# Attention with softmax: two-bank exponentials, three banks of plain scores, turned maxima and output through ScalarE and GpSimd

### What is the reference?

```python
x  = L0_attn_x
xn = _layernorm(x)
# attention: a second layer norm with gain and bias, then 16 heads of width 8
a = layernorm(xn) * ln_g + ln_b
q, k, v = a @ Wq + bq, a @ Wk + bk, a @ Wv + bv        # each [B, T, 16, 8]
w = softmax(einsum('bnhd,bmhd->bnmh', q, k) / sqrt(8), axis=2)
y = einsum('bnmh,bmhd->bnhd', w, v).reshape(B, T, D)
# experts: w2(silu(w1 x) * w3 x) for the top 2 of 8, weighted, plus 2 shared ones
return x + y + moe(xn)
```

### What does the change do?

The plain scores have three PSUM banks in place of four. The turned scores have two slots of two banks each in place of three single banks: TensorE fills a slot with the units of two heads, and ScalarE takes the exponentials of both in one instruction of 1024 columns. The transposed maxima and the transposed output leave the ring of the plain scores and go through the ring of the turned ones, the maxima one step later in each group. ScalarE negates the maxima into the shift row and copies the output into a new tile in SBUF, o_raw. From there VectorE takes the reciprocals of the sums and GpSimd multiplies, with waits on a new semaphore, attn_done. Helpers that number the units and pick their banks are rewritten to match; where the numbers would not fit a whole turn of the ring, one unit counts for two.

```diff
-    SLOTS_S = 4
+    SLOTS_S = 3
+    SLOTS_T = 2
...
+        o_raw = sb("o_raw", [P, T], F32)
...
-        ps_t = ctx.enter_context(nc.psum_tensor("ps_t", [P, BANKS, T], F32))
+        ps_t = ctx.enter_context(nc.psum_tensor("ps_t", [P, SLOTS_T, 2, T], F32))
         ps_out = ctx.enter_context(nc.psum_tensor("ps_out", [P, T], F32))
...
-        EXTRA = {(0, 6): "vt", (1, 4): "xa", (2, 4): "q", (3, 0): "k", (3, 4): "v"}
+        EXTRA = {(0, 1): "max", (0, 5): "out", (0, 6): "vt", (1, 1): "max", (1, 4): "xa", (2, 1): "max",
+                 (2, 3): "q", (2, 5): "out", (3, 1): "max", (3, 2): "k", (3, 5): "v"}
         LEAD_KINDS = ("xa", "q", "k", "v", "vt")
+        LEAD_MAX = len(LEAD_KINDS)
         LEAD_T = 2 * len(LEAD_KINDS) - 1
-        PER_T = GROUPS * UNITS + len(EXTRA)
+        PER_T = GROUPS * STEPS + len(EXTRA) + 1
+        SKIP_T = (GROUPS - 1, STEPS - 1)
+        SKIPS_S = ((1, UNITS - 1), (3, UNITS - 1))
+        PER_S = GROUPS * UNITS + len(SKIPS_S)
         LEAD_S = 2 * UNITS + 1
-        PER_S = GROUPS * (UNITS + 1) + 2
-        assert LEAD_T % BANKS == 0 and PER_T % BANKS == 0 and 2 * PER_S % SLOTS_S == 0
+        assert PER_T % SLOTS_T == 0 and PER_S % SLOTS_S == 0 and SKIP_T not in EXTRA
...
+            def finish_output(n, g, par):
+
+                pool.wait_ge(recip_ready, n * 2 + (g // 2 + 1))
+                if not (fixed(n) and n < 2):
+
+                    pool.wait_ge(total_step, (n - 1) * TOTAL)
+                o = o_raw[:, :].rearrange("p (n j r) -> p n j r", n=NB, r=ROWS)
+                for i in range(2):
+                    dst = attn[:, par, :, (g + i) * GROUP * DH:(g + i + 1) * GROUP * DH].rearrange(
+                        "p n (j d) -> p n j d", d=DH)
+                    rb = recip[:, :, :, i:i + 1].broadcast_to([P, NB, GROUP, DH])
+                    pool.tensor_tensor(dst, o[:, :, :, i * PAIR_ROWS:i * PAIR_ROWS + DH], rb,
+                                       ALU.mult).then_inc(attn_done, 1)
...
+                    finish_output(b - 1, 2, 1 - par)
                     add_up(b - 1, 1 - par)
                 if prepares(b):
                     split_xa(b + 2)
                     split_q(b + 2, par)
+                finish_output(b, 0, par)
+                if prepares(b):
                     split_k(b + 2, par)
...
-                if not (fixed(unit) and unit < BANKS):
-                    pe.wait_ge(t_freed, unit - (BANKS - 1))
+                if not (fixed(unit) and unit < SLOTS_T):
+                    pe.wait_ge(t_freed, unit - (SLOTS_T - 1))
...
+            def scores_turned(b, g, s):
+
+                off = t_off(b, g, s)
                 t_free(t_base(b) + off)
-                rows = slice(j * ROWS, (j + 1) * ROWS)
-                pe.matmul(ps_t[:, t_bank(b, off), :], k_stack[rows, g, m * P:(m + 1) * P], q_stack[rows, g, :],
-                          start=True, stop=True, tile_position=(j * ROWS, 0)).then_inc(t_filled, 1)
+                for i in range(2):
+                    m, j = (2 * s + i) // GROUP, (2 * s + i) % GROUP
+                    rows = slice(j * ROWS, (j + 1) * ROWS)
+                    mm = pe.matmul(ps_t[:, t_bank(b, off), i, :], k_stack[rows, g, m * P:(m + 1) * P],
+                                   q_stack[rows, g, :], start=True, stop=True, tile_position=(j * ROWS, 0))
+                mm.then_inc(t_filled, 2 if skips_t(b, g, s) else 1)
...
-                pe.wait_ge(t_freed, t_base(b) + (t_off(b, g, m * GROUP + GROUP - 1) + 1))
+                pe.wait_ge(t_freed, t_base(b) + (t_off(b, g, 2 * m + 1) + 1))
...
-            def turn_maxima(use, at, par, maxima_at):
-
-                pe.wait_ge(s_freed, maxima_at)
-                pe.transpose(ps_s[0:UNITS, at, 0:P], maxima[:, par, :], ident[:, :]).then_inc(s_filled, 1)
-
-            def turn_output(use, at, pairs):
+            def turn_maxima(unit, at, par, uses):
+
+                pe.wait_ge(s_freed, uses)
+                t_free(unit)
+                pe.transpose(ps_t[0:UNITS, at, 0, 0:P], maxima[:, par, :], ident[:, :]).then_inc(t_filled, 1)
+
+            def turn_output(unit, at, pairs):
 
                 pe.wait_ge(oT_ready, pairs)
-                s_free(use)
-                turn_blocks(ps_s[:, at, :], oT[:, :].rearrange("p (n q) -> p n q", q=P)).then_inc(s_filled, 1)
+                t_free(unit)
+                turn_blocks(ps_t[:, at, 0, :], oT[:, :].rearrange("p (n q) -> p n q", q=P)).then_inc(t_filled, 1)
...
-                        scores_turned(b, g, 2 * s)
-                        scores_turned(b, g, 2 * s + 1)
+                        scores_turned(b, g, s)
                         if ahead(b, g):
                             for k in (2 * s, 2 * s + 1):
-                                scores(*s_use(b, par, "unit", g, k), g2, k)
+                                scores(*s_use(b, g, k), g2, k, 2 if skips_s(g2, k) else 1)
+                        kind = extra_at(b, g, s)
+                        if kind == "max":
+                            turn_maxima(*max_unit(b, g), (g + 1) % 2, maxima_of(b, g))
+                        elif kind == "out":
+                            turn_output(*out_unit(b, g), b * 2 + g // 2)
+                        elif kind:
+                            prep(kind, b + (1 if kind == "vt" else 2))
...
-                        if s == 0 and not at_end(b, g):
-                            use, at = s_use(b, par, "max", g)
-                            turn_maxima(use, at, (g + 1) % 2, use - 2 if ahead(b, g) else use)
-                        if s == 4 and g % 2 == 0 and not at_start(b, g):
-                            turn_output(*s_use(b, par, "out", g), b * 2 + g // 2)
...
+            def take_shift(unit, at, par):
+                act.wait_ge(t_filled, unit + 1)
+                act.activation(shift[:, par, :], ps_t[0:UNITS, at, 0, 0:P], ACT.Copy, scale=-1.0).then_inc(t_freed, 1)
+
+            def take_output(unit, at, pairs):
+
+                act.wait_ge(t_filled, unit + 1)
+                if not (fixed(pairs) and pairs == 1):
+
+                    act.wait_ge(attn_done, pairs * 2 - 2)
+                act.activation(o_raw[:, :], ps_t[:, at, 0, :], ACT.Copy).then_inc(t_freed, 1)
...
-                        act.activation(probs[:, m, j, :], ps_t[:, t_bank(b, off), :], ACT.Exp).then_inc(t_freed, 1)
-                        if k == 5 and g == 2:
+                        act.activation(probs[:, m, j:j + 2, :], ps_t[:, t_bank(b, off), :, :],
+                                       ACT.Exp).then_inc(t_freed, 2 if skips_t(b, g, s) else 1)
...
+                            take_shift(*max_unit(b, g), (g + 1) % 2)
+                        elif kind == "out":
+                            take_output(*out_unit(b, g), b * 2 + g // 2)
...
-            def make_shift(use, at, par):
-                dve.wait_ge(s_filled, use + 1)
-                dve.tensor_scalar(shift[:, par, :], ps_s[0:UNITS, at, 0:P], -1.0, None,
-                                  ALU.mult).then_inc(s_freed, 1)
-
-            def finish_output(use, at, n, g, par):
...
+            def invert_sums(unit, pairs):
+
+                dve.wait_ge(t_freed, unit + 1)
+                if not (fixed(pairs) and pairs == 1):
+
+                    dve.wait_ge(attn_done, pairs * 2 - 2)
+                o = o_raw[:, :].rearrange("p (n j r) -> p n j r", n=NB, r=ROWS)
...
                 dve.reciprocal(recip[:, :, :, :], o[:, :, :, DH:2 * PAIR_ROWS:PAIR_ROWS]).then_inc(recip_ready, 1)
-                if not (fixed(n) and n < 2):
-
-                    dve.wait_ge(total_step, (n - 1) * TOTAL)
-                dve.wait_ge(recip_ready, n * 2 + (g // 2 + 1))
-                for i in range(2):
-                    dst = attn[:, par, :, (g + i) * GROUP * DH:(g + i + 1) * GROUP * DH].rearrange(
-                        "p n (j d) -> p n j d", d=DH)
-                    rb = recip[:, :, :, i:i + 1].broadcast_to([P, NB, GROUP, DH])
-                    op = dve.tensor_tensor(dst, o[:, :, :, i * PAIR_ROWS:i * PAIR_ROWS + DH], rb, ALU.mult)
-                op.then_inc(s_freed, 1)
...
-                        if k == 1 and not at_end(b, g):
-                            make_shift(*s_use(b, par, "max", g), (g + 1) % 2)
-                        if k == 9 and g == 2:
-                            finish_output(*s_use(b, par, "out", g), b, 0, par)
-                        if k == 9 and g == 0 and not at_start(b):
-                            finish_output(*s_use(b, par, "out", g), b - 1, 2, 1 - par)
+                            take_maxima(*s_use(b, g, k), g % 2, k, 2 if skips_s((g + 2) % GROUPS, k) else 1)
+                        if k == 13 and g % 2 == 0 and not at_start(b, g):
+                            invert_sums(out_unit(b, g)[0], b * 2 + g // 2)
```

More of the change, by code:

```diff
@@ L183, in attention_block @@
         recip_ready = sem("recip_ready")
+        attn_done = sem("attn_done")
         PARAM_DMAS = 2
@@ L216, in extra_at, with extras @@
             kind = EXTRA.get((g, s))
-            if kind == "vt":
```

(136 more changed lines are left out.)

15 lines of the change are left out of this document (2 added, 13 removed).

### What does the profiler show before the change?

How to read it: one execution, slowest core, us unless ns; L and a number is a source line. 1 busy time by engine, 2 the same in 40 slices (tenths; PEclk the granted TensorE clock), 3 DMA queues, 4 the chain that set the end, 5 groups by cost and what they waited for, 6 DMA issues and landing times.

```text
span 1214.2 us, 28256 instructions
## 1 busy us (share of the span) xinstructions
PE 1087.2 (90%) x8392; PEld 605.4 (50%) x8392; DVE 998.2 (82%) x1914; ACT 873.5 (72%) x1624; POOL 615.0 (51%) x583
## 2 busy tenths in 40 slices
PE   3499999059999994899999999999999999999997
PEld 2278787047888882333444444444444444444332
DVE  6599876037888884899999999999999999999992
ACT  4456565047777771388888888888888888888887
POOL 4457777633333332334744654654653654564732
PEclk9799999569999996599999999999999999999999
DMA  7024543145666644033323332333233233323420
GB/s 230 18 86 137 191 144 125 55 122 164 186 182 182 183 138 106 15 63 89 71 64 79 73 73 65 78 74 68 67 79 70 66 74 70 78 61 70 107 46 28
DMA packets 111244, 117.67 MB, mean 97 GB/s; under 512 B 11600, under 2 KB 77520, under 8 KB 111184
## 3 DMA queue, kind: packets, MB, share of 16 engines
q1 hardware_dynamic: 102992, 100.14, 32.4%
q0 software_dynamic: 8192, 16.79, 4.6%
HBM read 47.68 MB, written 30.93 MB: 65 GB/s over the span
## 4 chain that ended last, share of the span: by engine, by line
PE 49%; DVE 4%; issue 3%; ACT 3%; POOL 2%; DMA 1%; POOLq 0%; ACTq 0%; SPq 0%; DVEq 0%
PE ps_out L514 20%; PE ps_t L501 19%; PE ps_s L492 4%; DVE maxima L684 3%; ACT probs L644 2%; PE ps_t L465 1%; PE ps_s L465 1%; PE ps_t L483 1%; PE ps_s L523 1%; PE ps_t L485 1%; ACT oT L625 1%; PE ps_t L484 1%; POOL routed L364 1%; DMA q_stack<-q_terms 0%; POOL xaT_lo L395 0%
## 5 line engine op out<-in xcount | busy, mean ns | idle before, releaser
L684 DVE TENSOR_REDUCE maxima<-ps_s 128x1 f32<-128x512 f32 x1024 | 633.2, 679 | 50.0 <-PE ps_s L492 43.5
L644 ACT ACTIVATE probs<-ps_t 128x512 f32<-128x512 f32 x1024 | 543.4, 598 | 61.9 <-PE ps_t L501 57.9
L514 PE MATMUL ps_out<-probs,v_one 128*18 128x256 f32 x4096 | 321.9, 387 | 11.1 <-ACT oT L625 8.0
L501 PE MATMUL ps_t<-q_stack,k_stack 32*128 32x512 f32 x1024 | 308.4, 497 | 1.5 <-ACT probs L644 1.4
L492 PE MATMUL ps_s<-k_stack,q_stack 32*128 32x512 f32 x1024 | 293.8, 504 | 7.4 <-DMA q_stack<-q_terms 6.1
L501 PEld LDWEIGHTS ps_t<-q_stack,k_stack 32*128 32x128 f32 x1024 | 132.4, 182 | 204.7 <-ACT probs L644 85.2
L1229 POOL DMA_INDIRECT slots_dram<-xn,slot_in x128 | 135.6, 1059 | 61.5 <-issue 41.2
L364 POOL DMA_INDIRECT routed<-routed_dram,slot_tile x128 | 123.3, 963 | 37.1 <-issue 36.1
L514 PEld LDWEIGHTS ps_out<-probs,v_one 128*18 128x18 f32 x4096 | 69.2, 96 | 138.8 <-ACT probs L644 85.9
L1424 POOL TENSOR_TENSOR t_w<-t_w_raw,t_w 128x768 fp32r<-128x768 f32 x39 | 72.2, 1850 | 130.3 <-ACT t_w L1520 130.3
L492 PEld LDWEIGHTS ps_s<-k_stack,q_stack 32*128 32x128 f32 x1024 | 128.6, 185 | 16.5 <-DVE maxima L684 8.2
(11 more groups left out here) (172 smaller groups left out, 1715.1 us busy)
## 6 DMA issues: line engine op xcount, KB each, us to landing
k_stack<-k_terms SPq DMA_DIRECT2D x64, 256.0 KB, 3.8
q_stack<-q_terms SPq DMA_DIRECT2D x64, 256.0 KB, 4.2
t_w_raw<-experts_dram SPq DMA_DIRECT2D x39, 384.0 KB, 3.3
t_xt<-slots_dram SPq DMA_DIRECT2D x39, 256.0 KB, 3.7
routed_dram<-t_y_out SPq DMA_DIRECT2D x39, 256.0 KB, 3.3
xn<-x_dram SPq DMA_DIRECT2D x16, 256.0 KB, 5.3
s_xt<-xnT SPq DMA_DIRECT2D x16, 256.0 KB, 3.0
s_res<-x_dram SPq DMA_DIRECT2D x16, 256.0 KB, 3.2
```

Of the source, the lines that this page charges most:

```text
L501: pe.matmul(ps_t[:, t_bank(b, off), :], k_stack[rows, g, m * P:(m + 1) * P], q_stack[rows, g, :], start=True, stop=True, tile_position=(j ...
L514: mm = pe.matmul(ps_out[j * ROWS:j * ROWS + 2 * PAIR_ROWS, cols], v_one[:, par, m, g * GROUP + j, c0:c0 + 2 * PAIR_ROWS], probs[:, m, j, c ...
L644: act.activation(probs[:, m, j, :], ps_t[:, t_bank(b, off), :], ACT.Exp).then_inc(t_freed, 1)
L684: dve.tensor_reduce(maxima[:, par, j * NB + n:j * NB + n + 1], ps_s[:, at, :], AX_X, ALU.max).then_inc(s_freed, 1)
```

### How long did it take before?

| | |
|---|---|
| median of three runs | 1215.89 us (1214.72 to 1216.34) |
| profiled execution, its own time | 1216.1 us |
| its span | 1214.2 us |
| TensorE busy | 1087.2 us (90%) |
| VectorE busy | 998.2 us (82%) |
| ScalarE busy | 873.5 us (72%) |
| GpSimd busy | 615.0 us (51%) |
| chain that ended last | PE 49%, DVE 4%, issue 3%, ACT 3% of the span |

### What was predicted before the run?

VectorE was taken to bound attention: 2.05 us less work a batch (33 us in 16), cut by waits and queueing to 0.8 us a batch, 13 us in all, gave 1203 us, range 1180 to 1224.

### What happened to the run time?

Change in run time: +2.8%.

The changed kernel takes 1249.72 us (median of four runs, 1248.77 to 1250.31) against 1216.12 for the kernel before: a ratio of 1.0276, 95% interval 1.0261 to 1.0291. It is 2.8% slower.

The account below looks back on a forecast made before the run.

Parts of the forecast that it names:

- VectorE sets the pace, and 2.05 us less work in a batch shortens it.: Attention stage: VectorE, busy 55.95 of 60 us, sets the pace; moving shifts and normalisation off it saves 2.05 us a batch.
- 0.8 us a batch remains.: Whole batch: after 1.2 us more at three projections and queueing in the exponential slots, 0.8 us is saved, 13 us in all.
- 32 wide exponentials save 0 to 2.5 us of ScalarE in a batch, and ScalarE stays near 37 to 38, under VectorE's 39.6.: ScalarE in attention: double exponentials save 0 to 2.5 us a batch, added reads and copies cost 2.4; it stays under VectorE.
- GpSimd can take the normalisation.: Attention output: GpSimd, busy 27.84 of 60 us, can take the normalisation from VectorE, 6.6 or 7.2 us in 300.
- The rival: Turned-score slots: small units delay the next pair and, through three plain banks, VectorE; 3 us more idle a batch, 1232 us; slower 0.28.

### Why was the prediction wrong?

The prediction was 1203 us with a range of 1180 to 1224. The kernel went the other way, to 1249.72.

The main cause is the ring of the turned scores, which became two slots of two banks, each of which a small unit (a turned maximum, a turned output or a projection) takes whole. With the same four banks as single ones, a small unit in one of them and narrow exponentials, a batch in the loop fell from 45.91 to 44.55 us, and the time from 1249.7 to 1231.7. When those single banks stayed but each small unit took two of them, a batch was back at 46.05 us.

The loss sits at one kind of small unit. Eleven of them pass through the ring in a batch, and behind each the next pair of turned scores needs the slot of the pair just ahead of it. But only behind the four turned maxima did that cost time. The steps that hold one and the steps right behind them took 12.1 us of a batch in the changed kernel, 10.4 with single banks and 12.3 with small units that take two of these; the other 24 steps took 33.8, 34.1 and 33.8. In the trace TensorE's matmuls stood idle 0.35 us until 852.65 behind a turned maximum, then ScalarE 0.53 and VectorE 0.37. A likely reason, not tried by itself, is that a turned maximum gives TensorE only 0.28 us of work while the exponential ahead takes 1.02; a turned output gives it 0.66 and a projection about 0.9.

The profiled span grew by 32.7 us, and comes back in three steps: 17.7 with single turned banks and narrow exponentials, 5.3 more with one bank given back from the turned scores to the plain ones, and 9.7 more with the maxima and outputs back in their old places, which is the kernel before.

- **"VectorE sets the pace, and 2.05 us less work in a batch shortens it."** This is the step that failed first. VectorE was busy 93% of the time, but it had no part in the chain of work that ended last from 700 to 1000 us of the kernel before: TensorE's matmuls were 93% of that chain, exponentials 2.5%. TensorE was busy 295.94 of the 300 us, and the prediction never weighed it as the limit. With the moved work alone (four plain banks, three single turned ones, narrow exponentials) VectorE was busy 40.2 us of a batch for 41.6, and a batch went from 44.58 to 44.91 us. VectorE lost 1.4 us of busy time and not 2.05, which was the sum of whole records, and VectorE's records overlap: eight maxima of 679 ns each fill 5.02 us.
- **"0.8 us a batch remains."** It was -1.33 us. The sum priced the lost bank of plain scores at 1.2 us in a batch and named the queue of small units in the coarse slots without giving it a price. The prices were the other way round: giving a plain bank to the turned ring with all else as it was added 4.5 us to the whole (1227.1 to 1231.7), and none of it in the loop, where a batch went from 44.91 to 44.55. Coarse slots added 18 us more.
- **"32 wide exponentials save 0 to 2.5 us of ScalarE in a batch, and ScalarE stays near 37 to 38, under VectorE's 39.6."** The outcome held: ScalarE was busy 38.1 us of a batch, and 39.8 with narrow exponentials in the coarse slots, where the kernel took 1255.6 us. A wide one took 1.02 us, a narrow pair there 1.08. The sum was looser than it says: 37.5 and 2.4, less 0 to 2.5, is 37.4 to 39.9. The Trainium skill, Perfetto Trace Analysis, section Optimizing Scalar/DVE Operations, says that grouping into larger operations can improve throughput if the engine is saturated. Here the wide ones gained 5.0 us from the first to the last copy of the output on an engine that was not: ScalarE was busy 258 of 300 us with the narrow ones.
- **"GpSimd can take the normalisation."** It had the time but not the place. The end was not in the sum at all: from the start of the last copy of the output the kernel took 12.8 us for 6.3, which is 6.5 of the 32.7 us. GpSimd waited 12.70 us for the reciprocals of the last batch's first half, and only then gathered that batch's routed results, 32 us after the batch's first exponential, where the kernel before gathered them after 10. With the sums alone put ahead of the second half's normalisation 11.6 us stayed; with the last gather ahead of the first half's too, and each small unit in two of four single banks, 8.0. So the order accounts for 4.8 us, and 1.7 are left.
- **The rival** (small units in coarse slots make the next pair wait, and three plain banks hand each wait on to VectorE, 1232 us) had the right mechanism for the main cause, though the four turned maxima made the loss and not every small unit. It was ranked below the wrong one and priced too low for the whole. Its 3 us more idle of VectorE in a batch is close: 5.7 us for 3.0, which is 2.7 more.

The same section of the Trainium skill adds that an engine that is not saturated but makes bubbles on others may be helped by breaking its instructions up. No run here gained by that alone: with narrow exponentials the kernel took 1255.6 us while the pair was freed as a whole, 1251.9 with each bank freed by itself and small units that take two, and 1231.7 only when each small unit took one bank.

What stays open: what made TensorE's batch 44.6 us long in the loop of the kernel before. The first, second and fifteenth batches stand outside the hardware loop, and took 42.7, 42.7 and 40.6 us there, and 42.6, 42.4 and 40.1 with the moves alone. They took 43 to 48 in every kernel with three plain banks. From the moves alone to four single turned banks, where a plain bank goes and a turned one comes, they grow by 2 to 4 us each, and why not those in the loop isn't known. Nor is what TensorE waited for in the 3 us behind the loop when small units took two single banks.

### What carries over to other kernels?

Before banks are merged into wider slots, count what else passes through that ring: a small unit costs a whole slot, and in a ring of two it takes away the double buffering around it. Here that cost time behind the shortest small units, the turned maxima, and not behind the others. A busy share of 93% does not make an engine the limit; look whether it is in the chain of work that ended last, and which engine's program order its inputs stand in. Work moved to an idle engine needs a place in that engine's order where its wait holds nothing up, the end of the program above all.

### What did the runs show of the hardware?

An exponential of 1024 columns over two banks took 1.02 us, two of 512 in a row 1.03 to 1.09: doubling the width saved 0.01 to 0.07 us here. A negated copy of 16x128 out of PSUM took 0.25 us on ScalarE and 0.27 on VectorE. The multiplication of the output, 128x128, took 418 ns on GpSimd from SBUF against 286 ns on VectorE from PSUM; spans of GpSimd are rough.
